# Ring pixels, parameters and a row issued by ScalarE's DMA queue, and three matrix products placed ahead of the last chunk's beta sums

**Trace summary.** How to read it: one execution, slowest core, us unless ns; L and a number is a source line. 1 busy time by engine, 2 the same in 40 slices (tenths; PEclk the granted TensorE clock), 3 DMA queues, 4 the chain that set the end, 5 groups by cost and what they waited for, 6 DMA issues and landing times.

```text
span 141.2 us, 2513 instructions; the slowest of 8 cores (138.5 to 141.2 us)
## 1 busy us (share of the span) xinstructions
PE 124.8 (88%) x949; PEld 95.2 (67%) x949; DVE 68.5 (48%) x200; ACT 61.0 (43%) x181; POOL 27.5 (20%) x39
## 2 busy tenths in 40 slices
PE   7999869989998999999999998996977858799960
PEld 2343537745854589899999993983566746489950
DVE  0047743533564463111020115465899999438762
ACT  3053321641635158541706600589868874022110
POOL 1011005303301500000000001005999640100001
PEclk9999999999999999999999999997799999999995
DMA  3799999999999999999840000000000000000000
GB/s 92 161 294 295 293 251 292 247 312 378 279 359 347 330 329 296 232 218 223 200 132 0 5 0 0 0 0 5 0 0 0 5 0 0 5 0 0 0 0 28
DMA packets 5181, 19.78 MB, mean 140 GB/s; under 512 B 969, under 2 KB 1618, under 8 KB 4466
## 3 DMA queue, kind: packets, MB, share of 16 engines
q1 hardware_dynamic: 5170, 19.63, 48.9%
HBM read 19.53 MB, written 0.10 MB: 139 GB/s over the span
## 4 chain that ended last, share of the span: by engine, by line
PE 45%; issue 18%; DVE 10%; DMA 9%; POOL 8%; ACT 4%; SPq 4%; POOLq 0%; ACTq 0%
PE bank L339 44%; DMA late<-in_tok_w 9%; POOL w L1350 5%; DVE w L1198 3%; SPq L307 2%; POOL rstd L1299 2%; DVE w L1210 1%; ACT early L793 1%; DVE st L975 1%; SPq L306 1%; ACT early L804 1%; POOL w L1345 1%; DVE h L980 1%; DVE pmT L1059 0%; PE bank L517 0%
## 5 line engine op out<-in xcount | busy, mean ns | idle before, releaser
L339 PE MATMUL bank<-const-bfloat16-1.0 128*128 128x512 bf16 x77 | 23.4, 433 | 0.9 <-PEq L1453 0.8
L1299 POOL TENSOR_TENSOR rstd<-ve,half_neg 128x1 f32<-128x1 f32 x7 | 3.9, 564 | 75.9 <-DVE ve L985 64.4
L830 ACT ACTIVATE he<-bank,cst 128x128 f32<-128x128 f32 x48 | 13.2, 374 | 12.5 <-PE bank L339 12.5
L339 PE MATMUL bank<-h2T,w 128*128 128x128 f32 (+1 forms) x192 | 18.6, 281 | 0.0
L339 PEld LDWEIGHTS bank<-h2T,w 128*128 128x128 f32 (+1 forms) x192 | 17.2, 189 | 1.2 <-issue 0.2
L339 PE MATMUL bank<-w,cst 128*128 128x128 f32 x96 | 13.6, 287 | 4.6 <-DVE w L1210 4.4
L1350 POOL TENSOR_TENSOR w<-b_sb,w 128x512 f32<-128x512 f32 x12 | 15.1, 1280 | 11.7 <-ACT b_sb L874 11.6
L339 PE MATMUL bank<-w,he 128*128 128x192 f32 x96 | 16.1, 326 | 0.0
L339 PEld LDWEIGHTS bank<-w,cst 128*128 128x128 f32 x96 | 11.5, 191 | 6.8 <-DVE w L1210 6.8
L339 PEld LDWEIGHTS bank<-w,he 128*128 128x128 f32 x96 | 15.5, 190 | 0.0
L1198 DVE TENSOR_TENSOR_SCAN w<-bank,w 128x512 f32<-128x512 f32 x12 | 14.6, 1219 | 1.7 <-POOL w L1350 1.7
(11 more groups left out here) (215 smaller groups left out, 158.8 us busy)
## 6 DMA issues: line engine op xcount, KB each, us to landing
w<-in_w SPq DMA_DIRECT2D x4, 1152.0 KB, 26.3
w<-in_w1a SPq DMA_DIRECT2D x4, 768.0 KB, 23.2
late<-in_tok_w SPq DMA_DIRECT2D x6, 480.0 KB, 9.7
late<-in_f SPq DMA_DIRECT2D x2, 864.0 KB, 26.2
w<-in_w1b SPq DMA_DIRECT2D x4, 384.0 KB, 23.4
qkv_w<-in_qkv SPq DMA_DIRECT2D x2, 432.0 KB, 16.8
f_w<-in_f SPq DMA_DIRECT2D x1, 864.0 KB, 28.1
xdt_wT<-in_xdt_wT SPq DMA_DIRECT2D x1, 576.0 KB, 14.2
```

Of the source, the lines that this page charges most:

```text
L339: return nc.tensor.matmul(o, l, r, start=first, stop=last)
L830: ins = act.activation(he[e % len(he)][:, m, :], HID[unit % len(HID)][:, k * T:(k + 1) * T], ACT.Gelu, bias=b1[:, e * HM + m:e * HM + m + 1])
L1299: G.tensor_tensor(rstd[:, n:n + 1], ve[:, n:n + 1], half_neg[:, n:n + 1], ALU.pow).then_inc(rstd_ready, 1)
```

**Timings so far.**

| what | value |
|---|---|
| time, median of 3 runs | 143.29 us (143.20 to 143.57) |
| profiled execution: its own time | 143.17 us |
| its span, slowest core (core 3) | 141.2 us; the other cores 138.5 to 140.6 us |
| PE busy, share of the span | 124.8 us, 88% (filler products included) |
| DVE, ACT, POOL busy | 68.5, 61.0, 27.5 us |
| longest share of the chain by DMA | 9%, all of it `late<-in_tok_w`, the weight chunks |
| folds (L943) | 22 of 414 ns, 5.4 us idle before them, 5.1 us of it on ACT's first shifts |
| DMA of a weight chunk | 480 KB, 9.7 us from issue to landing (median of 6) |
| DMA engines' share, 40 slices of 3.5 us | 3 7 9 9 9 9 9 9 ... (tenths) |

**Task.**

```python
x_right, x_left, x_down, x_up = ...          # x shifted by one pixel, zero padded
xc = jnp.concatenate((x, x_right, x_left, x_down, x_up), axis=1)
tokens = xc...reshape(B, h * wgrid, p * p * C5)   # 16 tokens of 3840 values each
mean, var = jnp.mean(tokens, -1), jnp.var(tokens, -1)
normed = (tokens - mean) * jax.lax.rsqrt(var + LN_EPS) * ln_gamma + ln_beta
return jnp.einsum('bnd,de->bne', normed, w) + b   # w: 3840 x 192
```

**Modification.** SyncE's queue issues the own pixels and then at once the weight chunks. Ring pixels, parameters and bias row are issued by ScalarE's queue, ahead of ScalarE's first wait. On TensorE `embed(3)`, `direct(4, 4)` and `embed(4)` stand ahead of `beta_chunk(5)`, which waits for the last weight chunk; before, they stood behind it, with `direct(5, 4)` ahead of `embed(4)`. What is computed is unchanged.

```diff
--- before.py
+++ after.py
@@ -298,9 +298,6 @@
         def _(sp):
 
             sp.dma_start(xb[:, 0:OWN, :], d["x"]).then_inc(x_in, 16)
-            sp.dma_start(xb[0:RING_ROWS, OWN:, :], d["x_ring"]).then_inc(x_in, 16)
-            sp.dma_start(pa[:, :], d["pa"]).then_inc(pa_in, 16)
-            sp.dma_start(tok_row[:, :], d["rows"][0:DIM].partition_broadcast(1)).then_inc(row_in, 16)
             for k in range(OWN):
                 if k == OWN - 1:
                     sp.dma_start(wring[:, :, :], d["tok_ring"]).then_inc(tokw_in[OWN], 16)
@@ -416,11 +413,11 @@
             embed(2)
             for k in range(RING):
                 beta_row(OWN * SHIFTS + k, pa[0:RING_ROWS, A_RBETA + k:A_RBETA + k + 1], wring[:, k, :], False)
-            beta_chunk(5).then_inc(beta_mm, 1)
             embed(3)
             direct(4, 4)
+            embed(4)
+            beta_chunk(5).then_inc(beta_mm, 1)
             direct(5, 4)
-            embed(4)
             pe.wait_ge(beta_copied, 1)
             mm(B[3][:, 0:DIM], select.broadcast_to([P, P]), beta_parts[:, :], False, True).then_inc(beta_sum_mm, 1)
             embed(5).then_inc(tok_mm, 1)
@@ -724,6 +721,9 @@
                 act.activation(xg[:, DIRECT.index((k, s)), :], xb[:, k, :], ACT.Copy, scale=pa[:, i:i + 1]
                                ).then_inc(xg_late, 1)
 
+            act.dma_start(xb[0:RING_ROWS, OWN:, :], d["x_ring"]).then_inc(x_in, 16)
+            act.dma_start(pa[:, :], d["pa"]).then_inc(pa_in, 16)
+            act.dma_start(tok_row[:, :], d["rows"][0:DIM].partition_broadcast(1)).then_inc(row_in, 16)
             act.wait_ge(sums_mm, 1)
             act.activation(mean_parts[:, :], B[0][:, 0:T], ACT.Copy).then_inc(sums_copied, 1)
             act.wait_ge(xc_ready, 1)
```

**Effect.** Slower: a run takes 4.4% more time than it did.

| | before | changed |
|---|---|---|
| time, median | 143.25 us | 149.93 us |
| ratio, 95% interval | | 1.0445 (1.0406 to 1.0485), slower |
| profiled execution: its own time, span of the slowest core | 143.17, 141.2 us | 150.15, 148.0 us (core 6) |
| first real products of TensorE, slowest core (all cores) | 5.53 us (4.9 to 5.6) | 9.61 us (8.3 to 9.6) |
| embedding's end, VectorE's `h` (L968), slowest core (all cores) | 22.89 us (20.2 to 22.9) | 29.06 us (27.3 to 29.1) |

The ratio leaves out one disturbed run of the changed kernel (162.88 us), which is in its median; by the ratio the changed kernel takes 149.6 us, 6.4 us more. At the end of the embedding the slowest core of the one is already 6.17 us behind the slowest core of the other (29.06 against 22.89 us), so the loss lies there. Behind it the slowest core takes 118.9 us to its span's end, against 118.3 us before.

A forecast was written before the change was run, and what follows sets the result against it. The prediction took the kernel, where the change acts, to be bound by the arrival of weights. An earlier landing of 1.05 us plus 0.35 us at the embedding's end made 1.4 us: 143.29 - 1.4 = 141.9 us, range 141.3 to 143.0 us.

The forecast's parts named there:

- First step: Start of the embedding: weights' first issue moves from 2.58 us to about 1.4 us earlier, counted as landing 1.05 us earlier.
- Second step: TensorE at the embedding's end: three products run before the last chunk's beta sums, so the end comes 0.35 us earlier.
- Third step: Parameters on ScalarE's queue: some delay beside weights is free, since VectorE's 22 folds would end near 19.2 us without waits.
- The way to slower: Parameters' packets queue behind weight chunks, land 3.5 us later, near 9 us; sums and folds shift; 144.3 us; slower 0.09.

**Why the prediction was wrong.**

The kernel was forecast to gain 1.4 us, from 143.3 to 141.9 us; it took 149.6 us, 6.4 us more than before.

**The main cause** is one small transfer, the parameters of the embedding, 36.5 KB, which TensorE's first sums need. Moved to ScalarE's queue and issued at the same moment as the 480 KB weight chunks, it took 8.4 us instead of 3.8 us to land, although it was issued 0.5 us earlier than before. With the parameters alone put back ahead of the weights, and everything else as changed, the kernel took 142.39 us. With the weights held until the parameters had landed, these took 3.9 us from ScalarE's queue: the queue itself is not slow, company on the DMA engines is. In the changed kernel, between 5 and 6 us, ScalarE's queue moved 34 small packets and SyncE's 35 large ones; the small ones took 3.9% of the engines' time and the large ones 74.8%, so the parameters came forward at the pace of the weights. The Trainium skill's page "DMA: Bandwidth & Descriptors", section "Queues, rings and completion order", says that each DMA engine alternates between the queues it has work for, a whole packet of descriptors at a time; by that rule, a small transfer on a second queue takes turns with the bulk on the first, and the trace agrees, with 34 packets against 35, and 8.4 us beside weights against 3.9 us without.

**First step, weights issued earlier land earlier: the issue moved as forecast, the landing did not.** Their first issue moved from 2.58 to 1.19 us, 1.4 us as forecast. An earlier landing of 1.05 us was counted. In the changed kernel the last chunk landed at 18.4 us on average over the cores, against 18.2 us before, though it was issued 1.4 us earlier (4.9 against 6.3 us). With the parameters put back it landed at 17.2 us on average, 1.0 us earlier, with weights issued 0.9 us earlier. Each of these is one execution; another one with the loads as before had its last chunk at 17.8 us, so some 0.4 us of such a mean is scatter.

**Second step, the products moved ahead of the last chunk: right only where that chunk ends the embedding.** There, on one core of the run with the new order alone, the end followed the landing by 2.70 us instead of 3.10 us, 0.4 us where 0.35 us was counted. But the term left out TensorE's own length: from the first sums to the embedding's end its program takes 15.2 us in the old order and 16.0 us in the new one, at full clock. Alone, the new order made no difference: 143.08 us, ratio 0.9981 (0.9950 to 1.0011).

**Third step, "some delay costs nothing": this is the one that failed.** The parameters were to compete with weights on the other queue, and the sum put their delay at nothing. It took the slack from VectorE's 22 folds, which would end near 19.2 us without waits (from 9.9 us on, 22 of 0.41 us end at 18.9 us). The first reader of the parameters is TensorE, which works in program order, and nothing behind its first sums can pass them. Before the change the slowest core's embedding ended 17.36 us after its first sums, held by the weights; three cores took 15.2 to 15.3 us, the length of TensorE's own program, and had no slack of their own. With the new order the slowest core had 1.4 us (17.36 less 16.00). The parameters' delay moved its first sums by 4.08 us, so 2.7 us of it went into the end even at full clock. The sign of it was in the trace of before: on two cores the embedding's end came 3.2 and 3.4 us behind the last chunk, not 3.10 us as on the six others, so the weights did not set it.

**The way to slower was named, with its landing near 9 us (measured 8.3 to 9.6 us), but priced at 144.3 us and slower as a whole was given 0.09.** The price followed the folds again, and it lacked the clock. TensorE stood idle for 4.6 us on the slowest core, and its granted clock was at 0.50 from 8 to 16 us, 1.2 instead of 2.4 GHz. With 20 more filler products, which closed the gap, the clock stayed at 1.00 from 4 to 20 us on all cores and the kernel took 146.89 us: about 2.7 us of the loss were clock. The Trainium skill's page "TensorE: Matmul & The Clock Gate", part 1, section "What's actually happening", says that the default state is throttled and activity releases it; the rows here show the fall behind the idle stretch and full clock without one.

The sum of the slowest cores, at the embedding's end: first sums 4.08 us later (5.53 to 9.61), clock 3.45 us (19.45 from first sums to end instead of 16.00), and 1.36 us back, since the weights no longer end the stretch (17.36 to 16.00). Together 6.17 us, of a measured 6.4 us.

In times, each by its ratio to the kernel before at 143.25 us: 142.6 us with the parameters kept ahead of the weights; 146.9 us with them late and TensorE kept busy; 149.6 us with them late and TensorE idle. Lateness costs 4.3 us and the clock 2.7 us. Of the 1.4 us that the change was forecast to bring, 0.6 us was there once the parameters were out of the way.

**What to carry to other kernels.**

A small transfer that starts the chain should not be moved to a second queue on which it runs beside bulk transfers. Issued 0.5 us ahead of the weights in the same queue, the parameters took 3.3 to 4.6 us; beside them on the other queue, 7.0 to 8.4 us. When a late input is priced, follow the first engine that needs it through its program order, and add what an idle TensorE loses in clock afterwards. Before crediting an earlier arrival, look for cores on which it already came early, and see what ended the stage there. An earlier issue is not an earlier landing: look at the landing itself.

**What the runs showed that was not expected.**

- A transfer of 36.5 KB took 8.4 us from issue to landing beside 480 KB chunks on the other queue, but 3.9 us from the same queue without them. The ring pixels, 96 KB, issued 0.45 us ahead of the weights on ScalarE's queue, took 3.7 us on the slowest core; whether that head start is what kept them out of it was not tried.
- Being ahead in the same queue shields only in part. The own pixels, 384 KB, stay ahead of the weights on SyncE's queue; they took 3.0 to 3.7 us before and 3.8 to 6.0 us in the changed kernel, where the weights follow at once. They landed before the parameters on every core, so this held nothing up.
- Holding the weights back by 2.5 us made their last chunk only 0.8 us later, and issuing them 1.4 us earlier, with the parameters beside them, did not bring it earlier.
- TensorE's clock row reads 1.00 in the first 4 us, but fillers start 0.43 us apart there, and later seven take 1.70 us.
- Between the first sums and the embedding's end, TensorE's program took the same 16.00 to 16.01 us on all eight cores once neither clock nor weights interfered, so a difference in that number is evidence by itself.
